# Moving two semaphore waits of VectorE inside the step of a recurrence

**Profiler page.** The page is one execution under the profiler, slowest core; times in us unless marked ns, Lnnn a source line. Parts: engine busy times, 40 slices in busy tenths (PEclk is TensorE's granted clock), DMA queues, the critical chain, the costliest instruction groups (busy, mean ns, idle before and its releaser), DMA issues. The chain is left out here.

```text
span 6685.5 us, 348101 instructions
## 1 busy us (share of the span) xinstructions
PE 6175.3 (92%) x146092; PEld 4989.1 (75%) x146092; DVE 4767.4 (71%) x26672; ACT 2625.0 (39%) x11278; POOL 232.0 (3%) x1036
## 2 busy tenths in 40 slices
PE   5999999999999999999999999999996999999999
PEld 4888888888888888888888888888884555555555
DVE  6777777777777777777777777777775666556666
ACT  1444444444444444444444444444442333333333
POOL 0000000000000000000000000000000000000000
PEclk6656565555556555655555555655566999999999
DMA  2000000000000000000000000000002101010111
GB/s 67 10 17 10 17 20 11 17 11 17 10 20 10 17 10 17 10 17 20 11 17 10 17 10 20 10 17 10 17 10 72 32 33 36 33 36 26 39 39 35
DMA packets 65454, 143.33 MB, mean 21 GB/s; under 512 B 7440, under 2 KB 7440, under 8 KB 63888
## 3 DMA queue, kind: packets, MB, share of 16 engines
q1 hardware_dynamic: 63888, 120.88, 5.8%
HBM read 87.04 MB, written 33.82 MB: 18 GB/s over the span
## 5 line engine op out<-in xcount | busy, mean ns | idle before, releaser
L566 PEld LDWEIGHTS psum<-mem,w1m_hi 128*128 128x128 f16 x32768 | 1821.9, 103 | 467.6 <-DVE mem L404 438.1
L566 PE MATMUL psum<-mem,w1m_hi 128*128 128x24 bf16 x32768 | 1930.0, 181 | 204.8 <-DVE mem L404 178.4
L566 PEld LDWEIGHTS psum<-hid,w2t_hi 128*128 128x128 f16 x32768 | 1836.3, 103 | 349.6 <-DVE hid L514 341.9
L566 PE MATMUL psum<-hid,w2t_hi 128*128 128x24 bf16 x32768 | 1970.3, 181 | 104.1 <-DVE hid L514 41.3
L566 PE MATMUL psum<-hid,w2t_lo 128*128 128x24 bf16 x32768 | 1950.0, 180 | 0.2 <-issue 0.2
L566 PE MATMUL psum<-mem,w1m_lo 128*128 128x24 bf16 x32768 | 1909.2, 180 | 0.0
L566 PEld LDWEIGHTS psum<-hid,w2t_lo 128*128 128x128 f16 x32768 | 1859.8, 104 | 0.3 <-issue 0.3
L566 PEld LDWEIGHTS psum<-mem,w1m_lo 128*128 128x128 f16 x32768 | 1835.6, 103 | 0.0
L344 ACT ACTIVATE hid<-pre_sum 128x16 f32<-128x16 f32 x4096 | 805.1, 216 | 1045.3 <-DVE pre_sum L507 1023.7
L507 DVE TENSOR_REDUCE pre_sum<-psum 128x16 f32<-128x64 f32 x4096 | 816.4, 223 | 485.9 <-PE psum L566 482.8
L514 DVE TENSOR_TENSOR hid<-hid 128x16 f32<-128x16 f32 x8192 | 954.7, 171 | 0.0
(11 more groups left out here) (212 smaller groups left out, 7111.5 us busy)
## 6 DMA issues: line engine op xcount, KB each, us to landing
xa<-in_x SPq DMA_DIRECT2D x72, 256.0 KB, 4.2
rows_l<-x SPq DMA_DIRECT2D x9, 2048.0 KB, 9.8
xc<-in_x SPq DMA_DIRECT2D x68, 256.0 KB, 3.5
x<-xo SPq DMA_DIRECT2D x65, 256.0 KB, 2.9
xr<-x SPq DMA_DIRECT2D x64, 256.0 KB, 2.7
out<-o SPq DMA_DIRECT2D x64, 256.0 KB, 2.1
adj_sb<-in_adj SPq DMA_DIRECT2D x1, 4096.0 KB, 13.2
adj_m<-in_adj SPq DMA_DIRECT2D x1, 4096.0 KB, 22.0
```

The costliest lines, as they stand in the source:

```text
L566: last = nc.tensor.matmul(banks[m // per][:, at:at + W], w[i][:, k, m * P:(m + 1) * P], parts[:, k, :, :], start=first and m % per == 0 an ...
```

**Timings so far.**

| what | before |
|---|---|
| median of 3 runs (lowest to highest) | 6686.61 us (6685.62 to 6687.15) |
| the profiled execution: its time, its span | 6687.23 us, 6685.5 us |
| TensorE matmul busy, share of the span | 6175.3 us, 92% |
| VectorE busy | 4767.4 us, 71% |
| ScalarE busy | 2625.0 us, 39% |
| GpSimd busy | 232.0 us, 3% |
| mean granted TensorE clock | 0.67 |
| granted clock from 190 to 4990 us (recurrence) | 0.57 |
| granted clock from 5200 to 6685 us (second layer) | 0.99 |

**Task.**

```python
h = jnp.maximum(_layernorm(x, axis=-1), 0.0)
def step(memory, token):                       # memory, token: (8, 512)
    h = jnp.concatenate([token, memory], axis=-1)
    h = jax.nn.gelu(h @ W1.T + b1, approximate=False)     # (8, 1024)
    proposed = h @ W2.T + b2
    g = jax.nn.sigmoid(proposed)
    memory = memory * (1.0 - g) + proposed * g
    return (memory, memory)
_, mems = jax.lax.scan(step, init, x_t)        # 1024 steps
x = x + mems                                   # then the second layer
```

**Patch.** The step's first wait of VectorE, on the semaphore `mem_added` that VectorE's own copy at the end of the step before raises, is deleted; GpSimd still waits for the same semaphore. The wait on `hist_done`, raised by GpSimd's copy of the step before, is moved from behind `between()` to before the last rest of the hidden layer.

```diff
-                    dve.wait_ge(mem_added, now)
                     take_sum(0)
                     take_sum(1)
                     take_sum(2)
...
                     hid_rest(1, 1)
                     hid_rest(3, 0)
                     hid_rest(2, 1)
+                    dve.wait_ge(hist_done, now)
                     hid_rest(3, 1)
                     between()
-                    dve.wait_ge(hist_done, now)
                     sum_products(dve, 0, now)
                     difference(dve, 0, now)
                     update(dve, 0, twice)
```

**After the run.** Run time went down by 1.2%.

| what | before | after |
|---|---|---|
| median (lowest to highest, runs) | 6686.11 us (6685.22 to 6687.15, 4) | 6602.68 us (6601.65 to 6603.22, 4) |
| ratio of after to before | | 0.9875 (95% interval 0.986 to 0.9891) |
| span of the profiled execution | 6685.5 us | 6601.0 us |
| instructions in the span | 348101 | 347077 |
| mean granted TensorE clock, recurrence (from 190 us on) | 0.57 | 0.60 |

The change made the kernel 1.25% faster, 83.4 us, and all of it lies in the recurrence: 83.4 us over 1024 steps is 81 ns a step. One instruction a step is gone (348101 - 347077 = 1024).

What follows compares the result with a forecast made beforehand. The recurrence was taken as bound by a loop of short dependent operations through TensorE, VectorE and ScalarE, about 4.8 us a step. With likeliest 1 or 2 us gained, at most 11 either way, it forecast 6685 us, range 6674 to 6697.

Steps and rivals of the forecast that it cites:

- no change was called the likeliest: Whole kernel: a time within 0.2% of before got chance 0.70, over 0.2% faster 0.18, over 0.2% slower 0.12.
- That neither wait ends last in the loop: Recurrence loop, about 4.8 us a step: neither the deleted nor the moved wait is the last to end.
- That deleting the first wait frees nothing: First sum: the deleted wait had been over for more than 0.4 us, so deleting it frees nothing VectorE would use.
- That the wait ahead of the second layer's sum was free in the steps in which that sum waits for TensorE: Second layer's sum: in 777 steps it waited for TensorE, so a wait ahead of it cost nothing.
- The other 215 steps of the stretch: Second layer's sum, mostly steps with between-work: VectorE is late, and the old wait was mostly hidden too.
- The 0 to 0.05 us a step: Cost of stepping over a satisfied wait, either way in 215 to 222 steps: at most 11 us, likeliest 1 or 2 gained.
- That the moved wait is covered at its new place: Last rest: its dependency on its group's first rest, made two operations earlier, should cover most of the moved wait.
- The strongest way to the other side: Last rest: moved wait delays it and later work about 0.08 us in 222 VectorE-bound steps, 18 us, giving 6704 us.

**Why the prediction was wrong.**

The kernel took 6602.68 us against 6686.11 before; 6685 us was predicted, with a range of 6674 to 6697 us, and no change was called the likeliest. The main cause of the 83 us is that two of VectorE's operations a step, which wait for TensorE, no longer have a second wait beside that one; freed of it alone, the first sum gave 27.9 us and the second layer's sum 58.8. In the trace of the kernel before the late wait stands at both in a semaphore instruction of its own (1024 records each) and the satisfied one on the operation, and the operation started 65 ns after the separate instruction did, in the median: 92 ns from TensorE's signal to either sum, where the changed kernel has 23. With both waits kept where they were and only their order turned round, so that the late one rides on the operation, the kernel took 6587.03 us against 6683.86 for the kernel before, timed beside it.

- **That neither wait ends last in the loop** was right. The first sum waits for TensorE in all steps of both traces, and the addends' copy had ended at least 0.35 us before it; the history copy had ended at least 1.3 us before the last rest and 2.0 us before the second layer's sum. Turning the order round, which keeps both waits, gave more than the change did; so neither copy was really waited for.
- **That deleting the first wait frees nothing** was wrong. This is the first failed step. It reasoned from "satisfied long ago" to "free", and took for granted that the satisfied wait is dealt with while VectorE is idle, which no row showed. The records show the other order: the late wait stands first, alone, and starts 28 ns behind TensorE's signal, and the sum with the satisfied wait starts 65 ns behind that. Deleted alone it gave 27.9 us. With both edits the sum came 69 ns sooner after the copy, but 44 of them were given back before the first complete rest. The first rest had started 33 ns after the end of its Gelu; now it starts 93 ns after it (medians) and 140 to 142 ns behind the start of the third sum in 90 of 100 steps, held up behind that sum, which goes by TensorE's pace: it starts 24 and 23 ns after TensorE's signal (medians), and the second and third sums stand 209 and 211 ns apart in the mean, before and after.
- **That the wait ahead of the second layer's sum was free in the steps in which that sum waits for TensorE** failed in the same way, and it was the larger term. Moved alone it gave 58.8 us. The stretch ahead of that sum shrank by 69 ns in plain steps (1431 to 1362). The other 215 steps of the stretch, which the prediction took for bound by VectorE, were mostly not: the view of waits lists no idle time under 0.15 us, and in all but 49 of 1016 steps the sum of the kernel before started 91 to 104 ns behind TensorE's signal, so that signal had ended the wait. The 0 to 0.05 us a step at which the prediction put the cost of a satisfied wait was its estimate, and no row showed it; the runs showed 69 ns a release.
- **That the moved wait is covered at its new place** was right for plain steps and wrong for a part of those with between-work. The last rest came 78 ns later behind the one before it (118 to 196 ns in the mean), the same effect, now against the wait on its own group's first rest: it starts 93 ns behind that rest's signal, where it started 23 ns behind it before (medians), and 24 with the order of the pair turned round. In plain steps that was hidden (the stretch to the second layer's sum is 1362 ns, and 1360 with the order of that pair turned round). In the 64 steps that write output rows (L488) it pushed that work back, and the stretch grew from 1475 to 1566 ns; turned round it is 1472. In the 288 others with between-work 52 ns were won, and 65 with the pair turned round; through what the order of the pair is worth 13 ns there is open. With the order of that pair turned round the kernel took 6589.14 us.
- **The strongest way to the other side**, a delay of 0.08 us at the last rest, the author's estimate, was sized rightly (0.078 us), but its cost was about 11 us and not 18 (0.09 us in 64 steps, 6 us, and little in the others), and it was set against gains that the sum did not have.

The sign was there to be read in the trace of the kernel before: the semaphore instructions recorded at the line of the wait on TensorE, 1024 times, and the one at 2000.54 us, 65 ns ahead of the sum at 2000.605. The prediction read only VectorE's operations, and there the time between a release and an answer is counted as waiting for the releaser: that wait is listed as 0.47 us a step before and 0.40 after, though TensorE's signal for the first sum comes 540 ns behind the start of the addends' copy in both.

**What to carry to other kernels.**

Where an operation on the path that sets the time has two waits, look in the trace for which of them stands in a separate semaphore instruction, and time the other order. In the kernels timed here the wait written directly before the operation stood in the separate instruction, in all 1024 steps, and the one written ahead of it on the operation: at the first sum the separate one waits for semaphore 125 in the kernel before and for 161 with the order turned round, at the second layer's sum for 147 and 160, at the last rest for 140 in the changed kernel and for 160 with the order turned round. The sums started 92 ns behind TensorE's signal with the late wait in the separate instruction, and 23 or 24 ns behind it with the late wait on the operation (medians). So in this kernel the late one was to be written first (96.8 us less), or the early one taken to another operation (58.8 us less for the moved wait alone, though the 64 steps with L488 lost 91 ns each there). What an "already satisfied" wait cost could be told only with its place in the pair: both orders keep it, and they lie 69 ns a release and 1.4% of the kernel's time apart.

**What the runs showed of the hardware.**

A separate semaphore instruction has a record of 21 ns on VectorE, and where the late wait was in it, the operation behind it started 64 to 66 ns after it in over 90 of 100 steps: at both sums of the kernel before and at the last rest of the changed one. With the order turned round it was over early, 346 ns ahead of the first sum in the median, and was hidden: the stretch from the copy to the first sum was 562 ns, against 563 with the wait deleted.

In the recurrence of the kernel before, the record of a matmul of the steps (L566) lasts 181 ns in the median, and the next one starts 27 ns behind its start.

The granted clock of the recurrence rose from 0.57 to 0.60 as the step grew shorter; why was not tested. It is not the main cause: in the plain steps that lie wholly in stretches with a granted clock of 0.5, the step fell from 4827 ns (440 steps) to 4739 (414), and to 4737 (395) with only the order turned round. Over all plain steps it fell from 4815 to 4715, so by estimate some 12 ns of their 100 go with the larger share of steps at a granted clock of 1.0, where a plain step took 4747 ns before (46 steps) and 4629 after (63).
